# Cross-attention row sums: the last block's main keys are added on GpSimd and VectorE, and TensorE makes two passes instead of three

## What was changed

The order of the plan changes in step 0: VectorE gets a token "A", and "sum" of the group before moves behind the values ("p") and the following scores. GpSimd adds the first pair of the last block (112 partitions) to `partial`, and VectorE adds the second pair. The masked pass over the last block's main keys is gone; the pass over `partial` now comes second, behind waits for both additions.

```diff
-CROSS_STEPS = (("T0", "S", "T1", "S", "sum", "p", "S"),
+CROSS_STEPS = (("T0", "S", "T1", "A", "S", "p", "S", "sum"),
...
+    LAST = MAIN - (TT - 1) * P
...
             last = probs[:, (TT * h + TT - 1) % PB]
-            by_head(ps_t[i % 2][:, 0, :], lambda u: last_keys[:, 0, :], last, True, False, products_done)
-            by_head(ps_t[i % 2][:, 1, :], lambda u: last_keys[:, 1, :], last, True, True, products_done)
-            pe.wait_ge(*added.at(4 * (h + 1)))
-            by_head(ps_t[i % 2][:, 0, :], lambda u: ones[:, :], partial[:, h % 2], False, True, slot_ready)
+            by_head(ps_t[i % 2][:, 1, :], lambda u: last_keys[:, :], last, True, True, products_done)
+            pe.wait_ge(*added.at(5 * (h + 1)))
+            pe.wait_ge(*added_last.at(h + 1))
+            by_head(ps_t[i % 2][:, 0, :], lambda u: ones[:, :], partial[:, h % 2], True, True, slot_ready)
...
             if c == 2:
-                pool.wait_ge(*added.at(4 * h + pair + 1))
+                pool.wait_ge(*added.at(5 * h + pair + 1))
+            elif c == TT - 1:
+
+                pool.wait_ge(*added.at(5 * h + 3))
+                pool.tensor_tensor(total[0:LAST], total[0:LAST], probs[0:LAST, st % PB, 0:2, :], ALU.add
+                                   ).then_inc(added.sem, 1)
+                return
...
-                if key[1] % TT in (1, 2):
+                if key[1] % TT in (1, 2) or key[1] % TT == TT - 1 and key[2] == 0:
                     add(*divmod(key[1], TT), key[2])
...
+        def add_last(h):
+
+            total = partial[0:LAST, h % 2, 2:4, :]
+            dve.wait_ge(*added.at(5 * h + 4))
+            exp_done(dve, TT * h + TT - 1, 1)
+            dve.tensor_tensor(total, total, probs[0:LAST, (TT * h + TT - 1) % PB, 2:4, :], ALU.add
+                              ).then_inc(added_last.sem, 1)
...
+            elif key[0] == "A":
+                add_last(key[1])
```

More of the change, by code:

```diff
@@ L163, in back @@
     neg_max = place(nc, "cross_neg_max", [2, 32], at)
-    last_keys = place(nc, "cross_last_keys", [2, HW], at + 256)
+    last_keys = place(nc, "cross_last_keys", [HW], at + 256)
     peaks = place(nc, "f_peaks", [2 * EC + FC], at + 512)
@@ L244, in back @@
     for key in plan:
-        for part in {"p": ("p",), "d": ("d",), "sum": ("sum_last", "sum_dca")}.get(key[0], ()):
+        for part in {"p": ("p",), "d": ("d",), "sum": ("sum_dca",)}.get(key[0], ()):
             product_at[(part, *key[1:])] = len(product_at)
@@ L272, in back @@
         sem(n) for n in ("slot_ready", "slot_read", "added", "products_done"))
+    added_last = sem("added_last")
     inverse_done, output_read, out_done = sem("inverse_done"), sem("output_read"), sem("out_done")
@@ L401, in load_z @@
                 product(sp, "p", NH - 1, 1)
-                sp.wait_ge(*added.at(4 * NH))
+                sp.wait_ge(*added.at(5 * NH))
+                sp.wait_ge(*added_last.at(NH))
             else:
@@ L704, in exponentials @@
                     product(act, "d", h)
+                    act.wait_ge(*slot_ready.at(slot_at["sum", h] + 1))
                 else:
-                    act.wait_ge(*added.at(4 * h + (2 if c < 2 else 4)))
+                    act.wait_ge(*added.at(5 * h + (2 if c < 2 else 4)))
             if pair == 0:
@@ L1044, in vector @@
                     dve.memset(eps[:, :], LN_EPS)
-                    dve.tensor_scalar(last_keys[:, 0, :], ones[:, :], masks[:, 0:1], None, ALU.mult)
-                    dve.tensor_scalar(last_keys[:, 1, :], ones[:, :], masks[:, 1:2], None, ALU.mult
+                    dve.tensor_scalar(last_keys[:, :], ones[:, :], masks[:, 1:2], None, ALU.mult
                                       ).then_inc(keys_set.sem, 1)
```

## The computation

```python
y_dca = y[:, -DCA:, :]                      # DCA = 16
y_main = y[:, :-DCA, :]                     # 496 keys
ctx = _attn(q, k, v)                        # softmax over the 496 main keys
ctx_dca = _attn(q, k_dca, v_dca)            # softmax over the 16 others
ctx = ctx + DCA_WEIGHT * ctx_dca
```

## Where the time went without the edit

| What | Value |
|---|---|
| median of three runs | 1439.76 us |
| the profiled execution's own time | 1433.8 us |
| its span | 1431.5 us |
| PE busy | 1325.8 us (93%) |
| DVE busy | 942.2 us (66%) |
| ACT busy | 784.2 us (55%) |
| POOL busy | 785.2 us (55%) |
| cross-attention, 870 to 1134 us: PE / DVE / ACT / POOL busy | 255.53 / 194.81 / 177.98 / 180.91 of 264.00 us |
| granted TensorE clock there | 0.99 of full speed |

### One profiled run, no edit

The page is one execution under the profiler, slowest core; times in us unless marked ns, Lnnn a source line. Parts: engine busy times, 40 slices in busy tenths (PEclk is TensorE's granted clock), DMA queues, the critical chain, the costliest instruction groups (busy, mean ns, idle before and its releaser), DMA issues.

```text
span 1431.5 us, 20023 instructions
## 1 busy us (share of the span) xinstructions
PE 1325.8 (93%) x6891; PEld 770.1 (54%) x6891; DVE 942.2 (66%) x1537; ACT 784.2 (55%) x1023; POOL 785.2 (55%) x421
## 2 busy tenths in 40 slices
PE   8999998888888888889999999999998999999996
PEld 6876433333333333335787764444443578888885
DVE  7766767787877787763634687888884385434343
ACT  4221456666676666564685766677766433232331
POOL 5332357767767756752766357666667958501011
PEclk9999889999999999999999999999999999999999
DMA  7464212232222242104472787679864356010100
GB/s 283 177 240 142 82 48 62 76 88 75 83 83 69 56 114 63 53 31 131 146 273 100 226 265 204 184 226 276 234 192 132 122 191 237 1 59 1 59 31 29
DMA packets 95276, 184.07 MB, mean 129 GB/s; under 512 B 15300, under 2 KB 17732, under 8 KB 94664
## 3 DMA queue, kind: packets, MB, share of 16 engines
q1 hardware_dynamic: 95176, 182.77, 41.1%
HBM read 113.24 MB, written 68.42 MB: 127 GB/s over the span
## 4 chain that ended last, share of the span: by engine, by line
PE 39%; issue 30%; DVE 12%; POOL 11%; ACT 5%; DMA 2%; SPq 0%; POOLq 0%; DVEq 0%; ACTq 0%
PE self_ps_o L1837 8%; PE self_ps_s L1789 6%; PE self_ps_t L91 6%; DVE self_neg_max L2259 6%; POOL cross_partial L850 5%; PE self_ps_s L91 4%; PE self_ps_t L1812 3%; PE self_ps_t L1822 2%; PE self_ps_t L1826 2%; ACT self_probs L2004 2%; PE self_ps_o L91 2%; PE self_ps_t L1914 1%; POOL cross_out L857 1%; POOL f_down_lo L909 1%; POOL f_up_lo L904 1%
## 5 line engine op out<-in xcount | busy, mean ns | idle before, releaser
L2259 DVE TENSOR_REDUCE self_neg_max<-self_ps_s 128x1 f32<-128x512 f32 x512 | 322.7, 682 | 117.9 <-PE self_ps_s L1789 117.9
L2004 ACT ACTIVATE self_probs<-self_ps_t 128x1024 f32<-128x1024 f32 x256 | 248.6, 1021 | 115.7 <-PE self_ps_t L1812 112.8
L2131 POOL TENSOR_TENSOR self_partial<-self_probs 128x1024 f32<-128x1024 f32 x64 | 156.9, 2470 | 161.6 <-ACT self_probs L2004 161.6
L1789 PE MATMUL self_ps_s<-self_k_stack,self_q_stack 48*128 48x512 f32 x512 | 176.2, 447 | 38.2 <-DVE self_neg_max L2259 31.5
L939 DVE TENSOR_REDUCE cross_minima<-self_ps_s 128x32 f32<-128x512 f32 x256 | 162.2, 681 | 21.3 <-PE self_ps_s L524 16.3
L1837 PE MATMUL self_ps_o<-self_probs,self_v 128*32 128x512 f32 x1024 | 143.0, 631 | 22.9 <-DVE self_first L2275 11.8
L2131 POOL TENSOR_TENSOR self_partial<-self_partial,self_probs 128x1024 f32<-128x1024 f32 x64 | 156.8, 2471 | 2.5 <-ACT self_probs L2004 1.3
L709 ACT ACTIVATE cross_probs<-self_ps_t 128x1024 f32<-128x1024 f32 x128 | 125.5, 1020 | 44.6 <-PE self_ps_t L547 43.2
L1789 PEld LDWEIGHTS self_ps_s<-self_k_stack,self_q_stack 48*128 48x128 f32 x512 | 77.8, 194 | 125.7 <-DVE self_neg_max L2259 113.0
L91 PE MATMUL self_ps_t<-f_y_hi,f_up_hi 128*128 128x512 f32 x352 | 137.4, 390 | 0.9 <-DVE f_y_lo L1005 0.5
L91 PE MATMUL self_ps_t<-f_y_lo,f_up_hi 128*128 128x512 f32 x352 | 137.0, 389 | 0.0
(11 more groups left out here) (302 smaller groups left out, 2724.2 us busy)
## 6 DMA issues: line engine op xcount, KB each, us to landing
self_q_stack<-scratch_q SPq DMA_DIRECT2D x192, 64.0 KB, 2.2
self_k_stack<-scratch_k SPq DMA_DIRECT2D x192, 64.0 KB, 2.2
cross_q_stack<-scratch_cq SPq DMA_DIRECT2D x48, 256.0 KB, 5.4
cross_k_stack<-scratch_ck SPq DMA_DIRECT2D x48, 256.0 KB, 7.0
scratch_q<-parts SPq DMA_DIRECT2D x8, 1024.0 KB, 4.0
scratch_k<-parts SPq DMA_DIRECT2D x8, 1024.0 KB, 4.0
scratch_ck<-m_parts SPq DMA_DIRECT2D x16, 512.0 KB, 3.8
scratch_cq<-m_parts SPq DMA_DIRECT2D x16, 512.0 KB, 3.5
```

Source lines behind the costliest of these rows:

```text
L1789: pe.matmul(bank[:, :], q_stack[rows, h % SLOTS, pair, n * P:(n + 1) * P], k_stack[rows, h % SLOTS, pair, :], start=True, stop=True).then_ ...
L2004: act.activation(probs[:, st % PB, 2 * pair:2 * pair + 2, :], slot[:, :, :], ACT.Exp, scale=SCALE).then_inc(turn_read, 1)
L2131: pool.tensor_tensor(total, former if c == 1 else total, probs[:, st % PB, heads, :], ALU.add).then_inc(added, 1)
L2259: dve.tensor_reduce(neg_max[:, h % 2, col:col + 1], bank[:, :], AX_X, ALU.max, negate=True).then_inc(scores_read, 1)
```

## A guess before measuring

TensorE bounds cross-attention before; afterwards a loop through GpSimd's additions does. Losses of 13 us (groups with weight copy), some 3 us (groups without) and 4 us (last three groups) make +20 us: 1459 us, range 1444 to 1470.

## Measured

The kernel now needs 3.2% more time.

The changed kernel took 1482.18 us, the median of four runs (1472.14 to 1490.54), against 1439.61 us before (four runs). The ratio is 1.0321 with a 95% interval of 1.0272 to 1.0371. The forecast was 1459 us within 1444 to 1470: the right side, but the loss is over twice what was forecast.

A forecast was written before the change was run, and what follows sets the result against it.

The forecast's parts named there:

- GpSimd's chain: Cross-attention group: a fifth GpSimd addition of about 2.4 us joins a closed loop, making a group 18.7 us against 17.06.
- The eight groups with a weight copy: Cross-attention groups whose loop includes a weight copy of 1.36 us: they lose 1.6 us each, 13 us together.
- VectorE's addition stays hidden: Last block's second pair: VectorE's addition, about 1.2 us, comes when GpSimd's fourth addition ends and costs no time.
- The last three groups: End of cross-attention: GpSimd has split work queued ahead of the new addition, estimated at 4 us more.
- Groups without the weight copy: Other cross-attention groups: a loop of about 17.3 us, near what they take now, losing some 3 us together.
- The moved sum doesn't help: Sum placed behind the values: no gain, since it waits for GpSimd in either place; no size given.
- the strongest case for the other side: Loop has unseen slack, TensorE stays the limit, missing pass counts fully: 1426 us; faster by over 0.5% had chance 0.08.

## Afterwards

### Why the prediction had the side right and the size wrong

The main cause of the loss is twofold, and the prediction had one half. The changed kernel is 43 us (3.2%) slower than before. With VectorE's addition, which reads two SBUF operands, replaced by a maximum that reads one, at the same place and with the same waits, the kernel took 1454.99 us in place of 1482.18, only 1.5% more than the kernel before on that chip (1434.19). So about half of the loss, 22 to 27 us by the way of comparing, is VectorE's addition waiting for GpSimd, with the slower clock that this wait brings to TensorE. The rest, about 21 us, is GpSimd's longer chain: with GpSimd's fifth addition alone the kernel took 1456.38 us (1.4% more).

**GpSimd's chain: right.** The prediction added the fifth addition of GpSimd to a loop of additions, pass over the partial sums, Ln, Exp, weight copy and exponential, and came to 18.7 us for a group in place of 17.06. With only GpSimd's addition the groups take 18.56 us and the kernel 1456.38 us, 22 us more than before, where 20 were forecast for the whole change. The eight groups with a weight copy lost 12.0 us in that kernel, against 13 forecast.

**VectorE's addition stays hidden: this step failed.** The prediction priced it at 1.2 us and let it run beside GpSimd's fifth addition. Alone it takes 1.22 us, but beside GpSimd it had to wait: its median was 3.36 us, and it ended about 1.1 us after the end of a GpSimd instruction, first in each middle group (19.7 us in place of 18.6) and at its worst in the last group, where it took 13.21 us behind GpSimd instructions in a row and TensorE waited 7.41 us for it. With GpSimd's fifth addition taken out instead, the same VectorE instruction took 1.23 us in the middle groups and 5.96 to 10.87 us in the last three, where GpSimd has other work. VectorE's multiplications with one input from PSUM and one from SBUF, which also write to SBUF, took 0.69 us beside GpSimd and alone. The Trainium skill, "SBUF — State Buffer", section "Who interferes with whom", says that a VectorE instruction with two SBUF inputs contends with a GpSimd instruction that reads SBUF, and that one with at most one SBUF input, outside the two-port modes, doesn't; by that rule, the trace agrees in both directions: a median of 3.36 us with two inputs, 1.22 us with one.

**The last three groups: mis-sized.** The prediction gave them 4 us. From the Ln of the thirteenth group to that of the last the kernel before took 1132.67 - 1075.72 = 57.0 us. With GpSimd's addition alone it is 65.8 us, as it stands behind GpSimd's split work for the next projection, and 75.2 us in the changed kernel. The term measured 9 us for GpSimd and another 9 us for VectorE's waiting; with the one-input replacement it was 65.0 us. The two parts don't simply add: with VectorE's addition alone, and GpSimd's fifth left out, the same stretch took 74.9 us.

**Groups without the weight copy: the loop right, the loss not.** The prediction gave them a loop of about 17.3 us and a loss of some 3 us together. With GpSimd's addition alone their Lns stand 17.27 to 17.30 us apart, and from the second to the fifth the loss is 1.2 us. In the changed kernel it is 5.0 us (952.68 - 896.98 = 55.7 against 50.7 us), by the same miss on VectorE. The very first Ln also came 7.3 us later in the changed kernel (878.53 against 871.19) and 4.7 us later with GpSimd's addition alone, for which the prediction had no term. Of the 7.3 us, 2.7 had passed when GpSimd's first addition began (861.12 against 858.45); where these come from stays open.

**The clock: not in the prediction.** TensorE waits longer for the sums, and its granted clock falls more often. In the eight groups with the copy it was 1.00 before the change, 0.93 in the changed kernel and 1.00 with the one-input replacement. Two neighbouring groups of the changed kernel, by windows (window, length, busy us of PE, PEld, DVE, ACT and POOL, granted clock, DMA share, GB/s), show its price:

```profile
996.50:1016.20 19.70, 16.55 (x90) 6.68 (x90) 17.88 (x25) 12.76 (x14) 12.98 (x6) 1.00 0.73 195
1016.20:1036.80 20.60, 18.54 (x85) 7.90 (x89) 17.22 (x24) 12.79 (x14) 13.01 (x7) 0.84 0.72 198
```

At 0.84 the group took 0.9 us more. In these groups the lower clock came with VectorE's waiting and went with it, so it is counted within that half of the loss.

**The moved sum doesn't help: right, but it wasn't free either.** The prediction said that the sum waits for GpSimd in either place. With the sum back in its old place the changed kernel took 1488.24 us, no better; its groups got longer (20.2 to 20.6 us) as TensorE's clock fell in the wait. But the strongest case for the other side, 1426 us if TensorE were the only limit, was out of reach for a reason that the prediction hadn't seen. Without either addition the kernel took 1420.45 us with the sum in its old place, and 1430.57 us with the sum behind the values, where it stands in the change: there Ln starts later, and in the groups with the copy TensorE waits 1.09 us for ScalarE. So even free additions would have left nothing measurable against the 1434.19 us of before.

### What to carry to other kernels

Before work is moved to VectorE beside GpSimd, count the SBUF inputs of the instruction: with two of them it has to be priced as if it ran after the GpSimd instruction beside it, and where GpSimd works without a pause, at worst after all of its queue. When a pass of the busiest engine is removed, first close the loop through the others: here GpSimd had 0.89 us in hand, and 2.4 us were put into it. A pass that other engines wait for shouldn't be moved behind work that can wait, or its saving is taken back.

### What the runs showed of the hardware that was not expected

A VectorE addition with two SBUF inputs that starts while GpSimd works may find no turn between GpSimd's instructions when they follow each other without a pause. In the last group of the changed kernel it waited 12.1 us through nine of them (1171.85 to 1183.98) and was done 1.08 us later, and with VectorE's addition alone it waited in all of the last three groups until GpSimd stopped. It can also go the other way. In the changed kernel's first, fourteenth and fifteenth groups VectorE got its turn between two GpSimd instructions, and the next one of GpSimd took about 1 us longer. In the fifteenth that was GpSimd's addition, with 3.35 us instead of 2.37 (timeline of the changed kernel):

```profile
1146.66 2.53 POOL L876 TENSOR_TENSOR o_lo<-o_raw,o_hi 128x512 fp32r<-128x512 f32 x2
1146.77 3.50 DVE L985 TENSOR_TENSOR cross_partial<-cross_partial,cross_probs 112x1024 f32<-112x1024 f32 x1 [6.08 <-POOL cross_partial L860]
1149.11 3.35 POOL L856 TENSOR_TENSOR cross_partial<-cross_partial,cross_probs 112x1024 f32<-112x1024 f32 x1
```

VectorE probably ran here from about 1149.2, where GpSimd's two instructions end, to 1150.27. What decides whether it gets its turn in between wasn't tried. The waiting is shown as busy time of VectorE: its 16 additions sum up to 60.7 us, as much as its busy time had grown (60.5 us).
